# Two-layer block on one core: the second layer's reciprocals by logarithm, exponential and one Newton step

### What is the reference?

```python
def step(carry, kv):
    aa, bb, pp = carry
    kt, vt = kv
    ww = u + kt
    p = jnp.maximum(pp, ww)
    e1, e2 = jnp.exp(pp - p), jnp.exp(ww - p)
    y = (e1 * aa + e2 * vt) / (e1 * bb + e2)
    ww2 = pp + w
    p2 = jnp.maximum(ww2, kt)
    e1, e2 = jnp.exp(ww2 - p2), jnp.exp(kt - p2)
    return ((e1 * aa + e2 * vt, e1 * bb + e2, p2), y)
...
rwkv = jax.nn.sigmoid(r) * wkv
out = jnp.einsum('btc,dc->btd', rwkv, W_out)
```

### What was edited?

`time_mix_end` no longer calls VectorE's reciprocal. ScalarE computes a first value `T1 = exp(-ln(DE * 2^-64) - 64 ln 2)` (`inverse_guess`, in slots 1, 9, 16 and 21), and VectorE makes one Newton step from it, with the sign carried into the last product. `time_mix_end(0)`, `(1)` and `(2)` stand later in VectorE's order than before. ScalarE's `receptance(c)` waits for the last use of its buffer, and not for the product. `d_ready` counts 7 per block in place of 6, and `d_exp` 6 in place of 4; the waits on them are changed accordingly (left out below).

```diff
             def receptance(c):
                 act.wait_ge(s["rvk_ps"], 3 * c + 3)
                 if c:
-                    act.wait_ge(s["rw_ready"], c)
+                    act.wait_ge(s["d_ready"], 7 * c)
                 a.activation(ER, ps[6][:], ACT.Exp, scale=-1.0).then_inc(s["er_sb"], 1)
+
+            def inverse_guess(c):
+                act.wait_ge(s["d_ready"], 7 * c + 7)
+                a.activation(T1, DE, ACT.Ln, scale=2.0 ** -FAR).then_inc(s["d_exp"], 1)
+                act.wait_ge(s["d_exp"], 6 * c + 5)
+                a.activation(T1, T1, ACT.Exp, scale=-1.0, bias=FAR_LOG[:]).then_inc(s["d_exp"], 1)
...
                 if u == 1:
+                    inverse_guess(0)
                     gates_cols(0)
...
+                if u == 9:
+                    inverse_guess(1)
...
                 if u == 16:
+                    inverse_guess(2)
                     receptance(3)
                     state_exps(3)
...
+                if u == 21:
+                    inverse_guess(3)
...
             def time_mix_out(c):
...
-                link(v.scalar_tensor_tensor(DE, ER, 1.0, DE, ALU.add, ALU.mult))
+                v.scalar_tensor_tensor(DE, ER, 1.0, DE, ALU.add, ALU.mult).then_inc(s["d_ready"], 1)
 
             def time_mix_end(c):
-                link(v.reciprocal(DE, DE))
+                dve.wait_ge(s["d_exp"], 6 * c + 6)
+                link(v.scalar_tensor_tensor(DE, DE, LARGE, T1, ALU.min, ALU.mult))
+                link(v.scalar_tensor_tensor(DE, DE, 2.0, T1, ALU.subtract, ALU.mult))
                 if c >= 2:
                     dve.wait_ge(s["fin_ps"], c - 1)
-                v.tensor_tensor(RWT[c % 2], NU, DE, ALU.mult).then_inc(s["rw_ready"], 1)
+                v.scalar_tensor_tensor(RWT[c % 2], NU, -1.0, DE, ALU.mult, ALU.mult).then_inc(s["rw_ready"], 1)
...
             attention_add(NC - 1)
-            time_mix_end(0)
             x1_norm(NC - 1)
             time_mix(1)
+            time_mix_end(0)
             time_mix_first(1)
             mixed(0)
             time_mix_states(1)
             gates_in(NC - 1)
             time_mix_out(1)
-            time_mix_end(1)
             gates(1)
             dve.wait_ge(s["g_ready"], 2)
             gate_parts(slice(ST_TILES, NT), CH)
+            time_mix_end(1)
             time_mix(2)
             time_mix_first(2)
             mixed(1)
             time_mix_states(2)
             time_mix_out(2)
+            time_mix(3)
             time_mix_end(2)
-            time_mix(3)
             time_mix_first(3)
```

More of the change, by code:

```diff
@@ L3 @@
 from contextlib import ExitStack
+import math
 import concourse.bass as bass
@@ L19 @@
 LN_EPS = 1e-5
+FAR = 64
+LARGE = 3.0e38
 NORM_EPS = 1e-12
@@ L237, in build @@
         EPS = sb("eps", [P, 1])
+        FAR_LOG = sb("far_log", [P, 1])
         NQ = sb("norm2", [P, 128])
@@ L704, in keys @@
                 if c:
-                    act.wait_ge(s["d_ready"], 6 * (c - 1) + 2)
+                    act.wait_ge(s["d_ready"], 7 * (c - 1) + 2)
                 act.wait_ge(s["rvk_ps"], 3 * c + 1)
@@ L732, in state_exps @@
             def state_exps(c):
-                act.wait_ge(s["d_ready"], 6 * c + 3)
+                act.wait_ge(s["d_ready"], 7 * c + 3)
                 a.activation(D1, D1, ACT.Exp, scale=-1.0).then_inc(s["d_exp"], 1)
-                act.wait_ge(s["d_ready"], 6 * c + 4)
+                act.wait_ge(s["d_ready"], 7 * c + 4)
                 a.activation(D2, D2, ACT.Exp).then_inc(s["d_exp"], 1)
             def output_exps(c):
-                act.wait_ge(s["d_ready"], 6 * c + 5)
+                act.wait_ge(s["d_ready"], 7 * c + 5)
                 a.activation(F1, F1, ACT.Exp, scale=-1.0).then_inc(s["d_exp"], 1)
-                act.wait_ge(s["d_ready"], 6 * c + 6)
+                act.wait_ge(s["d_ready"], 7 * c + 6)
                 a.activation(F2, F2, ACT.Exp).then_inc(s["d_exp"], 1)
@@ L882, in scales2 @@
                 v.scalar_tensor_tensor(NB[:, tiles], MV[:, tiles, 0], -1.0, RH[:, tiles], ALU.mult, ALU.mult).then_inc(s["hscale_ready"], 1)
+            v.memset(FAR_LOG[:], -FAR * math.log(2.0))
             v.memset(EPS[:], LN_EPS)
@@ L1279, in time_mix @@
                 scan(PP[:, new], NEGW[:].to_broadcast([P, BLK]), KX, PP[:, 0:1], ALU.add, ALU.max).then_inc(s["d_ready"], 1)
-                dve.wait_ge(s["d_ready"], 6 * c + 1)
+                dve.wait_ge(s["d_ready"], 7 * c + 1)
                 v.scalar_tensor_tensor(PM, KX, FIRST, PP[:, now], ALU.add, ALU.subtract).then_inc(s["d_ready"], 1)
-                dve.wait_ge(s["d_ready"], 6 * c + 2)
+                dve.wait_ge(s["d_ready"], 7 * c + 2)
                 v.tensor_scalar(D1, PM, LEAD[:], 0.0, ALU.add, ALU.max).then_inc(s["d_ready"], 1)
@@ L1292, in time_mix_states @@
                 new = slice(1, BLK + 1)
-                dve.wait_ge(s["d_exp"], 4 * c + 2)
+                dve.wait_ge(s["d_exp"], 6 * c + 2)
                 dve.wait_ge(s["vx_sb"], c + 1)
@@ L1301, in time_mix_out @@
                 now = slice(0, BLK)
-                dve.wait_ge(s["d_exp"], 4 * c + 4)
+                dve.wait_ge(s["d_exp"], 6 * c + 4)
                 v.tensor_tensor(T1, F2, VX, ALU.mult).then_inc(s["vx_used"], 1)
```

### What does the profiler show before the change?

How to read it: one execution, slowest core, us unless ns; L and a number is a source line. 1 busy time by engine, 2 the same in 40 slices (tenths; PEclk the granted TensorE clock), 3 DMA queues, 4 the chain that set the end, 5 groups by cost and what they waited for, 6 DMA issues and landing times.

```text
span 482.5 us, 11388 instructions
## 1 busy us (share of the span) xinstructions
PE 423.8 (88%) x4436; PEld 237.3 (49%) x4436; DVE 294.9 (61%) x801; ACT 360.6 (75%) x486; POOL 168.5 (35%) x166
## 2 busy tenths in 40 slices
PE   6996979999999999999999799989894199988973
PEld 5883223433454544645546444433332088875753
DVE  5799997814334425334252131576657998879987
ACT  2868998996788797897888999999971256866521
POOL 4069100021130230311300035777710677603772
PEclk8898898999999999999999999999998589999998
DMA  6302022179478788797763376122210578951123
GB/s 161 90 1 45 1 43 47 34 174 366 131 220 298 238 254 267 211 336 222 217 218 121 100 218 205 51 72 73 61 30 1 143 243 249 226 136 38 44 64 96
DMA packets 63504, 69.29 MB, mean 144 GB/s; under 512 B 16142, under 2 KB 40363, under 8 KB 63451
## 3 DMA queue, kind: packets, MB, share of 16 engines
q1 hardware_dynamic: 58724, 59.52, 39.4%
q0 software_dynamic: 4320, 8.86, 9.3%
q10 hardware_dynamic: 406, 0.20, 0.1%
HBM read 56.81 MB, written 9.11 MB: 137 GB/s over the span
## 4 chain that ended last, share of the span: by engine, by line
PE 42%; DVE 22%; ACT 19%; issue 8%; DMA 7%; POOL 1%; POOLq 0%; DVEq 0%; ACTq 0%
PE bank L1624 14%; ACT region_b L691 10%; PE scores L1610 6%; DMA xn<-slot_out,slot_gather 4%; PE scores L1678 3%; PE scores L1666 3%; ACT xn L697 3%; PE bank L1688 2%; PE bank L1948 2%; PE scores L1936 2%; ACT L691 2%; ACT L697 2%; ACT region_b L759 1%; DVE region_a L1312 1%; PE bank L1643 1%
## 5 line engine op out<-in xcount | busy, mean ns | idle before, releaser
L691 ACT ACTIVATE region_b<-scores 128x1024 f32<-128x1024 f32 x256 | 241.3, 1051 | 36.1 <-PE scores L1610 35.3
L1624 PE MATMUL bank<-region_b 128*16 128x256 f32 x2048 | 138.8, 387 | 3.4 <-DVE av_out L980 3.1
L515 POOL DMA_INDIRECT region_a<-xn_rows,slot_token x32 | 32.5, 1017 | 155.9 <-DVE h_rows L1078 103.4
L1610 PE MATMUL scores<-region_b 32*128 32x512 f16 x512 | 71.3, 392 | 10.9 <-ACT region_b L691 7.8
L1624 PEld LDWEIGHTS bank<-region_b 128*16 128x16 f32 x2048 | 47.0, 96 | 60.2 <-issue 31.7
L1610 PEld LDWEIGHTS scores<-region_b 32*128 32x128 f16 x512 | 18.6, 91 | 71.3 <-ACT region_b L691 45.5
L534 POOL DMA_INDIRECT region_b<-xn_rows,slot_token x31 | 33.7, 1087 | 34.0 <-DVE slot_token L1266 24.0
L1078 DVE COPY h_rows<-scores 128x512 f32<-128x512 f32 x32 | 22.2, 692 | 24.6 <-PE scores L1666 24.6
L1094 DVE TENSOR_TENSOR slots_io<-bank,region_a 128x512 f32<-128x512 f32 x8 | 5.5, 692 | 50.2 <-PE bank L1688 50.2
L1666 PE MATMUL scores<-region_a,slots_io 128*64 128x512 f32 x128 | 32.8, 609 | 0.2
L1688 PE MATMUL bank<-region_a,xn 128*64 128x128 f32 x512 | 31.5, 276 | 0.4 <-issue 0.4
(11 more groups left out here) (294 smaller groups left out, 665.3 us busy)
## 6 DMA issues: line engine op xcount, KB each, us to landing
region_a<-in_L_ffn_w SPq DMA_DIRECT2D x64, 512.0 KB, 5.8
region_b<-w_both SPq DMA_DIRECT2D x31, 256.0 KB, 3.5
region_a<-in_L_ffn_b SPq DMA_DIRECT2D x17, 128.0 KB, 2.7
slot_out<-slots_io SPq DMA_DIRECT2D x8, 256.0 KB, 8.2
w_both<-region_a SPq DMA_DIRECT2D x2, 1024.0 KB
y_out<-region_b SPq DMA_DIRECT2D x7, 256.0 KB
region_a<-in_L_attn_x SPq DMA_DIRECT2D x4, 256.0 KB, 4.5
xn_rows<-xn SPq DMA_DIRECT2D x1, 1024.0 KB, 5.1
```

The costliest lines, as they stand in the source:

```text
L515: g.indirect_dma_start(ring_in[m % RING], None, xn_rows, bass.IndirectOffsetOnAxis(IDX[:, m:m + 1], 0), bounds_check=T - 1, oob_is_err=Tru ...
L691: a.activation(PR[:, n % PBUF, 2 * h:2 * h + 2, :], S[:, 2 * pair:2 * pair + 2, :], ACT.Exp, scale=SCALE).then_inc(s["exp_done"], 1)
L1610: last = mm(S[:, 2 * PAIR_OF[half] + j % 2], KT[head, hg, keys], QT[head, hg, BLK * c:BLK * c + BLK], start=True, stop=True)
L1624: last = mm(AV[32 * j:32 * j + VW, cols], VA[:, tile, HG * (g % NHG) + j, :], PR[:, st % PBUF, j, cols], start=(st == 0 and half == 0), st ...
```

### How fast was the old version?

| what | value |
|---|---|
| time, median of 3 (lowest to highest) | 488.57 us (486.99 to 493.33) |
| the profiled execution's own time | 484.26 us |
| its span | 482.5 us |
| PE busy | 423.8 us (88%) |
| ACT busy | 360.6 us (75%) |
| DVE busy | 294.9 us (61%) |
| chain that ended last, by engine | PE 42%, DVE 22%, ACT 19%, issue 8%, DMA 7% |
| granted TensorE clock, mean of the span | 0.958 |

### What was expected?

In the last 95 us TensorE and ScalarE were taken to set the pace first, VectorE from about 444 us to the end. Losses of 3.0 (block 0) and 2.5 (block 3) sum to 5.5 us, so 494 us, range 488.5 to 499.5.

### Faster or slower?

New time over old: 1.045, so slower.

The changed kernel takes 511.25 us (median of 4, 509.0 to 511.8) beside 488.43 us before (median of 4): slower, ratio 1.045, 95% interval 1.0378 to 1.0522, or 22.8 us. The prediction was 494 us, 488.5 to 499.5.

A forecast was written before the change was run, and what follows sets the result against it.

The forecast's parts named there:

- The loads, given 1 in 6: Rival: logarithm and exponential need different tables, so ScalarE loads one before each, two per block; near 501 us, chance 1 in 6.
- Block 0, a stall of 3.0 us: Product moved behind norm and `time_mix(1)`: passes end at 405.5, TensorE wanted it at 402.57; 3.0 us lost, not regained.
- Blocks 1 and 2, taken as even: Products of blocks 1 and 2: the later place costs about as much as the shorter passes give, so no net change.
- Block 3, 2.5 us: ScalarE's guess follows the seventh expert's relus; passes end at 467.9, before the change at 465.35; VectorE waits, losing 2.5 us.
- What VectorE was to save, 7.9 us: Four VectorE reciprocals of 3.35 us become eight passes of 0.69 us, taking 7.9 us from VectorE.

### Why was the prediction wrong?

The forecast of 494 us was the time before and two terms: 3.0 us for a stall of TensorE at block 0's product, and 2.5 us that VectorE loses in block 3. The product is the last VectorE pass of a block, which TensorE's output matmuls read. The guess is ScalarE's logarithm and exponential ahead of it.

**The main cause.** The change is 22.8 us slower because the product of each block of the recurrence now comes later: TensorE waits for it in blocks 0, 1 and 2, and in block 3 for VectorE's sums behind it. Some 9 to 11 us of it are eight table loads of 1283 ns on ScalarE, one before each logarithm and one before each exponential, with what follows from them: with one table that holds both functions, and nothing else altered, the kernel took 499.78 us instead of 511.25. The 12 us left are mostly two places in the program order. With one table, block 0's product put back to its old place and block 3's guess moved one slot earlier, the kernel took 491.49 us, 2.9 above the kernel before (ratio 1.0053, 0.9991 to 1.0116). TensorE's clock adds to the loss: with matmuls whose result is not read run in three stalls, and the loads kept, the kernel took 506.37 us.

**The loads, given 1 in 6: the step that failed.** The sum was built on a ScalarE that never changes its table, and a load before each activation stood only as a rival at 501 us. The trace shows two loads per pair, 8 for 4 pairs. With one table named by hand no load stands in the whole stretch. The Trainium skill ("ScalarE: Activation LUTs", Table sets) counts one load for a logarithm followed by an exponential, as one set has both. With the tables chosen automatically the trace differs, and the measurement decides; with that set named by hand the trace agrees. The trace before had shown what was at stake: each time gelu and exponential alternate, there is a load of 1.28 us. The rival's 501 us was also too small: it stood 7 us above the forecast, where the loads cost 9 to 11, and the kernel without loads took 499.78 us and not 494.

**Block 0, a stall of 3.0 us: right in size, in part by luck.** From the first state exponential to the product's matmuls TensorE took 22.4 us instead of 19.3, 3.1 more. In the changed kernel TensorE's wait there is another one, 2.4 us for a small copy (L740) that ScalarE does behind the guess and its loads; without the loads TensorE waits 3.2 us for the product itself, as forecast. What the forecast left out is the time behind the stall: without loads the stretch from that product to the next expert matmuls took 5.7 us instead of 4.0.

**Blocks 1 and 2, taken as even: wrong.** The forecast let the later place of the product cost about what the shorter passes give. TensorE stood 4.1 and 5.2 us before these products, where it had stood 0 and 0.9. Without the loads it still stood 1.4 and 2.45 us. The places account for that: with the reciprocal put back and the new places kept, TensorE stood 1.25 and 4.0 us. In block 1 VectorE spends the 2.0 us that the shorter passes save in waiting for the guess (1.97 us without loads). In block 2 it waits only 0.28 us, but 3.3 us of the next block's work now stand ahead of the passes.

**Block 3, 2.5 us: mis-sized.** From the start of the last block's state updates to its product VectorE took 7.3 us longer, and 5.4 us longer without the loads. The forecast kept the seventh expert's relus, which ScalarE does ahead of the guess, at the time they had in the old trace. But they follow TensorE, which by then was later than VectorE: counted from the first state exponential, the relus ended 15.2 us later than before, and VectorE was ready for the guess 13.2 us later. VectorE waited 9.4 us for the guess, and 7.3 without the loads. One slot earlier, without the loads, it waited 3.8.

**The clock, not counted.** The forecast priced a stall of TensorE by its length. After a stall of 4.1 us the granted clock was 0.50 (its level of 1.2 GHz) for the next 6 us, and the product took 2.07 us instead of 1.06. With matmuls run through most of that stall it stayed at 1.00 and the product took 1.16. Matmuls in three of the stalls gave back 3.5 to 4.2 us. What the clock costs once the loads are gone was not measured by itself.

**What VectorE was to save, 7.9 us: it came, and was worth nothing.** VectorE was busy 8.1 us less, and stood 17.0 us before the new passes, waiting for ScalarE. Even without loads, and with the two places set right, the kernel is not faster than before: VectorE still waits 9.6 us in that kernel for the four guesses.

Still open: whether the last 2.9 us are real, and whether they can be had back. The trace of that kernel puts them at blocks 1 and 2, where TensorE still stands 1.4 and 2.45 us; these two products back in their old places were not tried.

### What carries over to other kernels?

Before a second function goes to ScalarE, count the table loads that the built program will have, and price them in the chain of waits, not in ScalarE's busy time: here 10.3 us of loads stood in front of VectorE and TensorE. Work that is split over two engines should be placed by when its result is wanted, and the engine that lends its slot should be looked up in the new order of time, not in the old trace. A stall of TensorE costs more than its length when the clock falls behind it, as the product of 2.07 us instead of 1.06 shows.

### What did the runs show of the hardware?

- The logarithm and the exponential brought a load each, though a set with both exists and serves both without a load when it is named by hand: 8 loads against 0 in the stretch.
- A table load took 1283 ns. It began 0.01 us after the activations ahead of it had ended (403.43, then 403.44), and the next activation began 0.02 us after its end (403.44 + 1.28 = 404.72, start 404.74). The Trainium skill ("ScalarE: Activation LUTs", What ACT_TABLE_LOAD costs) adds some 1380 ns of drain to each switch; in this trace the switch costs the load alone, as the measurement has it.
- TensorE, stalled for 4.1 us after a stretch at the full clock, got the clock of 1.2 GHz for its next 6 us; when matmuls filled all but 0.7 us of such a stall it kept 2.4 GHz. After a stall of 2.45 us before block 2's product it came out both ways: the product took 1.16 us with one table alone and 1.71 with one table and both places.
